# A graph layer on one core: indices loaded by turns, and four gathered tiles of each chunk loaded row by row by SyncE and ScalarE

**Profile.** How to read it: one execution, slowest core, us unless ns; L and a number is a source line. 1 busy time by engine, 2 the same in 40 slices (tenths; PEclk the granted TensorE clock), 3 DMA queues, 4 the chain that set the end, 5 groups by cost and what they waited for, 6 DMA issues and landing times.

```text
span 3485.2 us, 65214 instructions
## 1 busy us (share of the span) xinstructions
PE 3308.0 (95%) x21664; PEld 2645.8 (76%) x21664; DVE 2222.4 (64%) x2907; ACT 346.7 (10%) x526; POOL 2613.1 (75%) x2759
## 2 busy tenths in 40 slices
PE   2699999999999999999999999999999999999996
PEld 1587778778777777787787777777787787787785
DVE  6566666666666666666666666667567567666665
ACT  2001001001001001001001011011011011011001
POOL 7777777777777777777777777777777777777775
PEclk9999999999999999999999999999999999999998
DMA  6222222222222222222222222222222222222221
GB/s 184 66 54 52 54 55 55 54 53 57 54 51 57 56 51 57 54 53 55 57 56 52 55 57 52 55 57 54 51 59 54 50 57 56 52 56 57 52 55 40
DMA packets 293594, 200.95 MB, mean 58 GB/s; under 512 B 131093, under 2 KB 246633, under 8 KB 292973
## 3 DMA queue, kind: packets, MB, share of 16 engines
q0 software_dynamic: 88160, 90.45, 13.0%
q1 hardware_dynamic: 198330, 92.75, 10.4%
q10 hardware_dynamic: 6738, 13.16, 1.3%
HBM read 189.44 MB, written 6.65 MB: 56 GB/s over the span
## 4 chain that ended last, share of the span: by engine, by line
PE 62%; DMA 11%; POOL 11%; issue 6%; DVE 5%; DVEq 1%; SPq 1%; POOLq 0%; ACT 0%
PE far_x L675 51%; POOL rows L260 11%; DMA rows<-x_be,index 6%; DMA index<-src_groups 5%; PE pre L357 5%; PE win L386 4%; DVE far_hot L662 2%; PE far_x L677 1%; DVE msg L374 1%; DVE wide_hot L686 1%; PE ps_node L428 1%; DVEq L407 1%; SPq L713 0%; PE ps_half L421 0%; PE ps_node L421 0%
## 5 line engine op out<-in xcount | busy, mean ns | idle before, releaser
L260 POOL DMA_INDIRECT rows<-x_be,index x2659 | 2516.4, 946 | 810.5 <-issue 744.0
L675 PE MATMUL far_x<-x_parts,far_hot 128*128 128x512 f32 x11232 | 2705.8, 397 | 0.0
L675 PEld LDWEIGHTS far_x<-x_parts,far_hot 128*128 128x128 f32 x11232 | 2078.9, 188 | 466.0 <-issue 4.8
L686 DVE TENSOR_TENSOR wide_hot<-far_x,far_mask 128x512 f32<-128x512 f32 x468 | 323.1, 690 | 877.9 <-PE far_x L677 866.5
L662 DVE TENSOR_TENSOR far_hot<-far_key,dve_const 128x1664 fp32r<-128x1664 int32 x468 | 879.4, 1879 | 2.3 <-DMA far_key<-far_keys 2.3
L393 ACT ACTIVATE msg<-msg 128x512 f32<-128x512 f32 x403 | 254.5, 631 | 2650.7 <-DVE msg L374 2650.7
L374 DVE TENSOR_TENSOR msg<-pre,rows 128x512 f32<-128x512 f32 x403 | 276.0, 685 | 247.4 <-DMA rows<-x_be,index 213.8
L357 PE MATMUL pre<-We_diag,edge 64*128 64x128 f32 x3224 | 295.5, 303 | 67.4 <-DVE msg L374 67.2
L357 PEld LDWEIGHTS pre<-We_diag,edge 64*128 64x128 f32 x3224 | 217.2, 191 | 172.1 <-issue 101.9
L692 DVE TENSOR_REDUCE rows<-wide_hot 128x64 f32<-128x512 f32 x468 | 321.2, 686 | 28.2 <-DVE wide_hot L686 2.8
L398 DVE TENSOR_TENSOR onehot<-dve_const,rel 128x512 f32<-128x512 f32 x403 | 276.0, 685 | 35.9 <-issue 21.0
(11 more groups left out here) (74 smaller groups left out, 306.5 us busy)
## 6 DMA issues: line engine op xcount, KB each, us to landing
edge<-edge_groups SPq DMA_DIRECT2D x403, 128.0 KB
rows<-x_be,index POOLq DMA_INDIRECT x2659
far_key<-far_keys SPq DMA_DIRECT2D x468, 64.0 KB
index<-src_groups SPq DMA_DIRECT2D x403, 4.0 KB
x_class<-x_classes ACTq DMA_DIRECT2D x13, 256.0 KB, 3.2
hT<-x_T ACTq DMA_DIRECT2D x2, 1568.0 KB, 15.1
xc<-x_chunks ACTq DMA_DIRECT2D x14, 224.0 KB
out<-y ACTq DMA_DIRECT2D x14, 224.0 KB, 3.0
```

The source lines that it names most:

```text
L260: pool.indirect_dma_start(out=rows[:, s, t * D:(t + 1) * D], out_offset=None, in_=of, in_offset=bass.IndirectOffsetOnAxis(ap=index[:, s, t ...
L675: nc.tensor.matmul(far_x[:, bank, :], far_hot[:, buffer, k, :], x_parts[:, part, k * CX:(k + 1) * CX], start=(k == 0 and part == 0), stop= ...
L686: nc.vector.tensor_tensor(far_picked[:], class_blocks(far_x[:, bank, :], CB), far_mask[:, bass.ds(far_table_row(turn, q, t), 1), :].to_bro ...
```

**Timings so far.**

| what | before |
| --- | --- |
| median of 3 runs (lowest to highest) | 3488.01 us (3486.53 to 3488.64) |
| profiled execution: its own time, its span | 3487.03 us, 3485.2 us |
| TensorE busy (matmuls) | 3308.0 us, 95% |
| GpSimd busy | 2613.1 us, 75% |
| VectorE busy | 2222.4 us, 64% |
| ScalarE busy | 346.7 us, 10% |
| chain that ended last | PE 62%, DMA 11%, POOL 11%, issue 6%, DVE 5% |
| granted TensorE clock, mean | 0.994 |

**Computes.**

```python
msg = jax.nn.relu(x[src] + edge_attr @ We + be)
aggr = jax.ops.segment_sum(msg, dst, num_segments=x.shape[0])
h = (1.0 + eps_gin) * x + aggr
h = jax.nn.relu(h @ W1 + b1) @ W2 + b2
h = jnp.where(h >= 0, h, NEG_SLOPE * h)
# layer norm with gamma, beta; then: layernorm(x + that)
```

**Modification.** The 128 nodes of a chosen tile are put as a list on one partition (`job_nodes`). Four entries of the list at a time are read into registers, and for each node one row is loaded with a DMA of its own from `x_be` (x with be added) into `job_rows`. Four tiles of a chunk are loaded so, tile 6 of one group in each of turns 0, 1, 2 and 4, from the second chunk on; in the last short chunk two. SyncE loads two of them, spread over all 30 groups of the chunk before the tile's group, ahead of the far keys of a group; ScalarE loads the two others in 26 of the groups, behind the relu, and copies each finished tile into its slot of `rows`. GpSimd leaves these tiles out. The number of TensorE's tiles stays at 36 of a chunk. Indices are loaded for six groups with one DMA, two turns ahead, into five buffers, where one DMA for each group went into three.

```diff
+DIRECT_Q = {0: 3, 1: 2, 2: 4, 4: 1}
+DIRECT_TILE = TG - 2
+JOBS = sorted(DIRECT_Q)
+LISTED_AT = {4: 0, 2: 0, 1: 12, 0: 15}
+SP_JOBS = {4: list(range(4, 19)), 1: [*range(19, 30), *range(4)]}
+ACT_JOBS = {2: [1, 2, 3, 5, 6, 7, 8, 10, 11, 12, 13, 14], 0: list(range(16, 30))}
+AT_ONCE = 4
+INDEX_AHEAD = 2
...
-        index = sb("index", [P, SLOTS, TG], I32)
+        index = sb("index", [P, TURNS_PER_CHUNK, TURN, TG], I32)
...
+        job_nodes = sb("job_nodes", [len(JOBS), P], I32)
+        job_rows = sb("job_rows", [P, len(JOBS), D])
...
         def near_tiles(turn, q):
-            return TG - sum(of == q for of, _ in far_tiles(turn))
+            return TG - sum(of == q for of, _ in far_tiles(turn)) - has_direct(turn, q)
...
                 dve.wait_ge(far_row_ready, far_index(turn, q, TG - 1) + 2)
+            if has_direct(turn, q):
+                dve.wait_ge(job_placed[turn.job], turn.chunk + 1)
...
             nc.scalar.activation(msg[:, s, :], msg[:, s, :], ACT.Relu).then_inc(relu_done, 1)
+            after, q_after = at(turn, q, 1)
+            if has_direct(after, q_after):
+                act_place(act, after, q_after)
+
+        def act_place(act, turn, q):
+
+            j, at_job = turn.job, JOBS.index(turn.job)
+            act.wait_ge(job_loaded[j], 16 * P * turn.chunk)
+            act.wait_ge(rows_added, TURN * turn.n + q + 1)
+            nc.scalar.activation(rows[:, q % SLOTS, DIRECT_TILE * D:(DIRECT_TILE + 1) * D], job_rows[:, at_job, :],
+                                 ACT.Copy).then_inc(job_placed[j], 1)
...
+        def load_rows(eng, engine, j, nth, group, groups):
+
+            batches, at_job = P // AT_ONCE, JOBS.index(j)
+            first, end = (k * batches // groups * AT_ONCE for k in (group, group + 1))
+            if first == 0:
+                eng.wait_ge(nodes_loaded[j], 16 * nth)
+                eng.sem_inc(job_begun, 1)
+            _, nodes = nc.values_load_multi_w_load_instructions(
+                job_nodes[at_job:at_job + 1, first:end], engines=(engine,), min_val=0, max_val=N - 1,
+                skip_runtime_bounds_check_because="src holds the numbers of rows of x")
+            for p, node in zip(range(first, end), nodes):
+                eng.dma_start(job_rows[p:p + 1, at_job, :], x_be[bass.ds(node, 1), :]).then_inc(job_loaded[j], 16)
...
-        def sp_index(sp, turn, q):
-
-            g, s = TURN * turn.n + q, q % SLOTS
-            sp.wait_ge(gathered[s], gathers(turn, q - SLOTS) if q >= SLOTS else 16 * turn.near[s])
-            sp.dma_start(index[:, s, :], src[bass.ds(g, 1)].rearrange("a p t -> (a p) t")).then_inc(index_loaded[s], 16)
+        def sp_index(sp, n, i, groups=TURN):
+
+            sp.dma_start(index[:, i, 0:groups, :],
+                         src[bass.ds(TURN * n, groups)].rearrange("g p t -> p g t")).then_inc(index_loaded[i], 16)
...
-                    def far_turn(turn):
+                    def far_turn(turn, chunk=None, i=0):
 
                         for q in range(TURN):
-                            sp_index(sp, turn, q)
                             sp_edge(sp, *at(turn, q, 1))
+                            if q == 4 and not (isinstance(turn.n, int) and turn.n + INDEX_AHEAD > TURNS):
+                                sp_index_ahead(sp, turn)
+                            if chunk is not None:
+                                sp_jobs(sp, chunk, i * TURN + q)
                             if is_double(turn, q):
                                 sp_far(sp, turn, q, TG - 1)
...
-                        for turn in whole_chunk(c)[2:]:
+                        for i in range(2, TURNS_PER_CHUNK):
                             for q in range(TURN):
-                                act_messages(act, turn, q)
+                                act_messages(act, turns_of[i], q)
+                                act_jobs(act, c + 1, i * TURN + q)
```

More of the change, by code:

```diff
@@ L121 @@
     early_row: object = None
+    chunk: object = 0
+    at: int = 0
+    job: object = None
 def build(nc, x, xT, x_chunks, x_classes, src, dst, far_rows, far_cols, edges, consts, We, be, W1, b1, W2, b2,
@@ L189, in build @@
         ln_eps = sb("ln_eps", [P, 1])
-        past = sb("past", [P, NG])
+        sq = sb("sq", [P, CW])
+        past = sq[:, 0:NG]
         counts = sb("counts", [P, 2])
@@ L197, in build @@
         y = sb("y", [P, CW])
-        sq = sb("sq", [P, CW])
         row_sum = sb("row_sum", [P, 2, BLOCKS])
@@ L217, in build @@
         class_added = sem("class_added")
+        nodes_loaded = {j: sem(f"nodes_loaded{j}") for j in JOBS}
+        job_begun = sem("job_begun")
+        job_loaded = {j: sem(f"job_loaded{j}") for j in JOBS}
+        job_placed = {j: sem(f"job_placed{j}") for j in JOBS}
         x_be_stored = [sem(f"x_be_stored{i}") for i in range(XB_BUFFERS)]
@@ L220, in build @@
         hT_loaded, const_loaded = [sem("hT_loaded0"), sem("hT_loaded1")], sem("const_loaded")
-        index_loaded = [sem(f"index_loaded{s}") for s in range(SLOTS)]
+        index_loaded = [sem(f"index_loaded{i}") for i in range(TURNS_PER_CHUNK)]
+        wide_index = [sem(f"wide_index{s}") for s in range(SLOTS)]
         edge_loaded = [sem(f"edge_loaded{s}") for s in range(SLOTS)]
@@ L251, in blocks, with gather_group @@
             return ap.rearrange("p (b f) -> p b f", f=D)
-        def gather_group(pool, s, nth, tiles=TG, of=x):
-            pool.wait_ge(index_loaded[s], 16 * nth)
+        def gather_group(pool, s, index_of, tiles=TG, of=x):
             pool.sem_inc(rows_begun, 1)
@@ L261, in gather_group @@
                     out=rows[:, s, t * D:(t + 1) * D], out_offset=None, in_=of,
-                    in_offset=bass.IndirectOffsetOnAxis(ap=index[:, s, t:t + 1], axis=0),
+                    in_offset=bass.IndirectOffsetOnAxis(ap=index_of[:, t:t + 1], axis=0),
                 ).then_inc(gathered[s], 16)
-        def load_group(sp, g, s):
-            sp.dma_start(index[:, s, :], src[g]).then_inc(index_loaded[s], 16)
-            sp.dma_start(edge[:, s, :], edges[g]).then_inc(edge_loaded[s], 16)
         def filled(turn, q):
@@ L281, in far_tiles, with has_direct @@
             return [(q, t) for q in range(TURN) for t in range(TG - 1 - (q in turn.doubles), TG)]
+        def has_direct(turn, q):
+            return turn.job is not None and q == DIRECT_Q[turn.job]
         def near_tiles(turn, q):
-            return TG - sum(of == q for of, _ in far_tiles(turn))
+            return TG - sum(of == q for of, _ in far_tiles(turn)) - has_direct(turn, q)
         def next_turn(turn):
@@ L304, in chunk_turns @@
                     turn = replace(turn, doubles=(EARLY, LATE), early_row=NFAR + NLATE + chunk)
+                has_job = i in DIRECT_Q and not (isinstance(chunk, int) and chunk == 0)
+                turn = replace(turn, chunk=chunk, at=i, job=i if has_job else None)
                 got.append(turn)
@@ L325, in tail_turn @@
         def tail_turn():
-            return next_turn(left_turns()[-1])
+            return replace(next_turn(left_turns()[-1]), chunk=NCHUNKS - 1, at=LEFT_TURNS)
         def gathers(turn, q):
@@ new lines, in nth_tile, with no_tile, act_list @@
+        def nth_tile(j, at_group, chunk):
+            return chunk + 1 if j * TURN + DIRECT_Q[j] < at_group else chunk
+        def no_tile(j, nth):
+            return isinstance(nth, int) and not 1 <= nth <= (NCHUNKS - 1 if j < LEFT_TURNS else NCHUNKS - 2)
+        def act_list(act, j, nth):
+            g = TURN * (TURNS_PER_CHUNK * nth + j) + DIRECT_Q[j]
+            act.wait_ge(job_placed[j], nth)
+            with nc.allow_non_contiguous_dma(reason="one node of each partition"):
+                act.dma_start(job_nodes[JOBS.index(j):JOBS.index(j) + 1, :],
+                              src[bass.ds(g, 1), :, DIRECT_TILE]).then_inc(nodes_loaded[j], 16)
@@ new lines, in sp_jobs, with act_jobs @@
+        def sp_jobs(sp, chunk, at_group):
+            for j, groups in SP_JOBS.items():
+                nth = nth_tile(j, at_group, chunk)
+                if at_group in groups and not no_tile(j, nth):
+                    load_rows(sp, mybir.EngineType.SP, j, nth, groups.index(at_group), len(groups))
+        def act_jobs(act, chunk, at_group):
+            for j, listed in LISTED_AT.items():
+                nth = nth_tile(j, listed, chunk)
+                if at_group == listed and not no_tile(j, nth):
+                    act_list(act, j, nth)
+            for j, groups in ACT_JOBS.items():
+                nth = nth_tile(j, at_group, chunk)
+                if at_group in groups and not no_tile(j, nth):
+                    load_rows(act, mybir.EngineType.Activation, j, nth, groups.index(at_group), len(groups))
@@ L701, in sp_edge, with sp_index_ahead, sp_wide_index @@
             sp.dma_start(edge[:, s, :], edges[bass.ds(g, 1)].rearrange("a p e -> (a p) e")).then_inc(edge_loaded[s], 16)
-        def sp_index(sp, turn, q):
-            g, s = TURN * turn.n + q, q % SLOTS
```

(111 more changed lines are left out.)

**Predicted.** GpSimd sets the pace at 255 us a chunk; relieved to 250 us, TensorE's 250.6 us bounds the gain at 55 us (3433 us). Late relus take about half, leaving 12.5 x 2.1 = 26 us: 3462 us, range 3430 to 3525 us.

**After the run.** About level: a run takes 0.37% less time than it did.

| what | before | after |
| --- | --- | --- |
| median of 6 runs (lowest to highest) | 3487.32 us (3486.24 to 3488.64) | 3475.39 us (3468.55 to 3480.61) |
| profiled execution: its own time, its span | 3487.03 us, 3485.2 us | 3468.55 us, 3466.7 us |
| ratio of the runs | | 0.9963, 95% interval 0.995 to 0.9975 |

The kernel became 11.9 us faster by the medians, 0.34%; the ratio of the runs gives 0.37%.

A forecast was written before the change was run, and what follows sets the result against it.

The forecast's parts named there:

- The two limits that it set against each other: Long middle of the run: GpSimd then needs 250 us a chunk, just under TensorE's 250.6 us.
- The loss that it put against them: ScalarE's late relus and the window sums behind them: about half of the 4.4 us a chunk lost, 2.1 us left.
- GpSimd sets the pace: Long middle of the run: 204 gathered tiles a chunk at 1.25 us, 255 us; 50 tiles fewer take 62.5 us off GpSimd.
- loading of indices by turns: Index loads ahead of GpSimd's gathers: brings little, since GpSimd seldom waits for them.
- The 305 ns of issue: GpSimd's gathers: 810.5 / 2659 us of issue ahead of each, added to its 946 ns to give 1.25 us.
- TensorE then holds a chunk at 250.6 us: TensorE, busy 255.49 of 260 us: at most about 4.4 us a chunk can be won, 55 us, or 3433 us.
- A row load costs 0.59 us: SyncE and ScalarE, 256 row loads each a chunk: priced at the 0.59 us between two run-time-addressed loads on SyncE.
- SyncE's fit barely: SyncE ahead of the keys: some 8 rows a group, 4.7 us and register loads, against a mean wait of 5.1 us.
- 12 of them beside a relu make ScalarE late: ScalarE in 12 groups a chunk: 7.1 us of rows plus relu exceed the 7.06 us period; two successive groups delay a relu.
- the 7.7 of the sum: ScalarE's group with 12 rows: 7.1 us of row loads with the relu's 0.63 us, more than a 7.06 us period.
- the prediction's slower case: Both engines issuing: rows cost 0.75 us or more, TensorE loses 8 us a chunk, 3533 us; slower by over 0.2%: 0.32.
- Half of the gain is lost by late relus: ScalarE's relus and TensorE's window sums: 2.1 of 4.4 us a chunk is left, 26 us, likeliest time 3462 us.

**Why the prediction was half right.**

It said 3462 us, within 3430 to 3525, and faster; 3475.39 us was measured, 11.9 us less than before where 26 had been forecast. The two limits that it set against each other held. The loss that it put against them did not come where it said, and that the time came near is luck: another loss, which it did not have, took most of the gain.

*GpSimd sets the pace at 1.25 us a tile, 255 us a chunk, and 50 tiles fewer are worth 62.5 us.* Right. A chunk took 255.3 us before. With the loading of indices by turns alone the time was that of before (3486.32 against 3488.76 us), also as forecast. (The 305 ns of issue in the price of a gather hold some waits: 744.0 of the 810.5 us are issue.) With the last group of ScalarE's loop left free, and the same tiles moved, the kernel took 3424.17 us, 64.6 us less than before.

*TensorE then holds a chunk at 250.6 us, so at most 55 us can be won.* Right where it was meant: in that run twelve chunks of 250.7 us saved 55.1 us, and TensorE was busy for 99.6% of three stretches of 260 us. The sum left out the ends of the run, 1.9 us ahead of these chunks and 5.2 us behind them, so the bound of 55 us was passed.

*A row load costs 0.59 us, SyncE's fit barely, and 12 of them beside a relu make ScalarE late when two such groups follow each other.* This step failed. A row load costs less: 12 took 4.67 us, 0.39 us each, with both engines loading rows, so the 0.75 us of the prediction's slower case (whose 3533 us lay beyond its own range) did not come either. From a relu's start to the next operation behind its 12 rows it was 6.05 us, not the 7.7 of the sum. TensorE waited for none of the relus behind, even where such groups followed each other, but for the one at the turn of the loop. SyncE still waits 989.7 us for VectorE ahead of its keys; with the indices by turns and no row loads it waited 2755.7, so a row took about 0.55 us of its waits, register loads included (an estimate: the difference over 3200 rows), and that fits. With only SyncE's two tiles loaded by rows the kernel took 34.4 us less than before. The 0.59 us was the distance between the issue of an index load and that of an edge load, neither of them a row load.

*Half of the gain is lost by late relus.* Relus were late, but not for the reason given. The loss was larger, 51 of 64.6 us, and came from one place that the prediction did not have: where ScalarE's loop over the chunks jumps back to its start, its turn. With 256 row loads the loop body is so long that each turn takes 3.9 to 4.7 us in which nothing is done, where it took 0.7 us. The last group of a pass held 12 row loads, so in one such turn ScalarE loaded `xc`, its last operation, 6.05 us behind the start of the relu, where with this group free it was 0.22 us; the next relu came late, and TensorE waited 2.4 to 3.3 us in each of 11 turns, 31.4 us in all. Twelve chunks saved 9.0 us instead of 55.1. Taking the row loads out of this one group, with none removed, brought the time from 3475.39 to 3424.17 us: that is the main cause, shown. It takes both parts, a long turn and a late arrival: in the kernel before with 768 semaphore increments, for which nothing waits, added to the loop a turn took 3.45 to 3.93 us and cost no time in the one run made (3486.15 us), as ScalarE had time to spare there; and behind the last pass, where the same 12 row loads stand but the loop does not turn, the relu was not late.

What makes a turn long is shown as far as this: more instructions in the loop are enough, no row load is needed, and the queue of instruction loads then moves 262 packets instead of 170 (351 with the change, where SyncE's longer loop adds to them). The Trainium skill, Runtime: NRT & Kernel Launch, section Instruction fetch mechanics, states: "A taken branch whose target isn't in the current 2-page window forces a DMA fetch of the target page before execution can continue". By that rule a body beyond the 512 instructions that it gives for most engines fetches at each turn. The trace agrees: 768 instructions more in a pass made a turn of 0.7 us one of 3.45 to 3.93 us. Where the limit lies was not tried.

*Most of the rest of the loss* goes with TensorE's clock. Behind 8 of the 11 waits the granted clock fell from 1.00 to 0.50, that is from 2.4 to 1.2 GHz. Windows of the change around one wait (stretch; busy time and instructions of each engine; PEclk, the granted clock, ahead of the two DMA columns):

```profile
1570.00:1576.00 6.00, 3.20 (x20) 2.40 (x18) 4.42 (x5) 1.91 (x2) 4.71 (x5) 1.00 0.43 106
1576.00:1578.00 2.00, 1.94 (x19) 1.26 (x20) 1.06 (x4) 0.00 (x1) 1.39 (x3) 0.78 0.08 21
1578.00:1580.00 2.00, 2.00 (x5) 1.07 (x4) 0.51 (x1) 0.98 (x2) 1.45 (x2) 0.50 0.53 113
1580.00:1582.00 2.00, 2.00 (x9) 1.62 (x8) 0.00 (x0) 0.92 (x2) 1.64 (x2) 0.87 0.46 64
```

Where the clock stayed up, a chunk less its wait took 250.3 to 250.8 us (three chunks: 253.83 - 3.27, 254.09 - 3.34, 253.06 - 2.76), as in the run with the last group free. Where it fell, 251.3 to 253.3 us. So a fall costs about 0.6 to 2.7 us, some 13 us of the profiled run (an estimate: what the eight chunks took above 250.7 us each). With the 31.4 us of waits that is 44 of the 46.1 us by which the twelve chunks are longer than in the run with that group free. The Trainium skill, TensorE: Matmul & The Clock Gate, section What's actually happening, states the same two levels, the lower one after idle time. The trace agrees with the levels, but a wait of 2.44 us was followed by a fall and one of 3.04 us was not. That the falls also make the runs spread over 12 us is argued, not shown: the slower runs have the lower mean clock (0.992 at 3468.55 us, 0.987 at 3480.61 us), but the waits are known for the fastest alone. With the late relus gone four runs lie 3.8 us apart, and there the one with the lowest mean clock, 0.98, is only 1.5 us slower than one with 0.995.

**What to carry to other kernels.**

Before work is moved to an engine with free time inside a long loop, look at where its loop turns: a body grown by hundreds of instructions added 2.7 to 4.0 us there once a pass, and the group ahead of the turn should be kept free of work. Give an idle engine its work by the slack of each group, not by the mean: here 12 loads in one group of thirty decided over 51 us. When two engines are nearly full, as GpSimd at 255 us of a chunk and TensorE at 250.6, a wait of about 3 us in each chunk on a third one that is 10% busy, with the falls of the clock behind it, took back most of the gain.

**What the runs showed of the hardware that was not expected.**

A turn of ScalarE's loop took 0.70 to 0.75 us with the short bodies and 3.45 to 4.7 us with the long ones, with the row loads (3.9 to 4.7) and with bare semaphore increments (3.45 to 3.93) alike. A load of one row of 256 bytes with its address from a register was issued every 0.39 us on ScalarE, while SyncE issued its own; GpSimd's gathers kept their 945 ns with 6400 of them in the run. TensorE's granted clock fell to 0.50 behind waits as short as 2.44 us, in 8 of 11 cases.
